# VectorE's loop over the middle chunks laid out as 13 copies

**Profile.** One profiled execution on the slowest core, in us unless ns is written; L12 is line 12 of the kernel. 1 busy time (PEld: TensorE's weight loads), 2 busy tenths in 40 slices (PEclk: granted clock), 3 DMA queues, 4 the chain that ended last, 5 costly groups with the idle time before them and its releaser, 6 DMA issues. The chain is left out here.

```text
span 2324.4 us, 32128 instructions
## 1 busy us (share of the span) xinstructions
PE 2121.8 (91%) x9824; PEld 935.4 (40%) x9824; DVE 1447.0 (62%) x1956; ACT 1483.1 (64%) x1520; POOL 138.8 (6%) x333
## 2 busy tenths in 40 slices
PE   2549999999999999999999999999999999999997
PEld 1223334344444434444443444444344444434332
DVE  6474655857566585756658575675857567583432
ACT  1115666867666686766668666666866666685775
POOL 2010000000000000000000000000000000000000
PEclk9778999999999999999999999999999999999999
DMA  4012242332324233232423324242332424232342
GB/s 102 9 36 84 71 110 84 110 92 91 111 84 122 81 111 93 87 111 87 122 81 110 94 83 112 90 123 79 110 96 82 113 88 125 77 111 88 118 132 82
DMA packets 119720, 220.44 MB, mean 95 GB/s; under 512 B 34496, under 2 KB 64064, under 8 KB 119616
## 3 DMA queue, kind: packets, MB, share of 16 engines
q1 hardware_dynamic: 119616, 219.42, 32.7%
HBM read 164.79 MB, written 20.97 MB: 80 GB/s over the span
## 5 line engine op out<-in xcount | busy, mean ns | idle before, releaser
L578 ACT ACTIVATE g<-hp,b1t 128x1024 f32<-128x1024 f32 x1024 | 1093.2, 1113 | 550.1 <-PE hp L1140 528.1
L1140 PE MATMUL hp<-ts,w1s 128*128 128x512 f32 x2048 | 745.9, 469 | 52.7 <-ACT g L578 47.8
L983 DVE SCALAR_TENSOR_TENSOR cw<-rp,b2t,wbs 128x1024 f32<-128x1024 f32 x256 | 328.4, 1283 | 394.9 <-PE rp L1160 314.1
L1140 PEld LDWEIGHTS hp<-ts,w1s 128*128 128x128 f32 x2048 | 349.5, 189 | 498.4 <-ACT g L578 269.7
L1160 PE MATMUL rp<-g,w 128*32 128x512 f32 x4096 | 508.9, 602 | 24.4 <-DVE comb L990 11.9
L1049 PE MATMUL mp<-c,fwk 128*128 128x512 f32 x512 | 245.2, 603 | 9.2 <-ACT AT L502 4.9
L1089 PE MATMUL mp<-c,fwv 128*128 128x512 f32 x512 | 229.4, 592 | 1.3 <-ACT c L551 1.3
L1160 PEld LDWEIGHTS rp<-g,w 128*32 128x32 f32 x4096 | 101.3, 109 | 279.7 <-issue 241.8
L1089 PEld LDWEIGHTS mp<-c,fwv 128*128 128x128 f32 x512 | 96.8, 189 | 102.1 <-issue 97.2
L1049 PEld LDWEIGHTS mp<-c,fwk 128*128 128x128 f32 x512 | 94.4, 190 | 105.8 <-issue 80.3
L1125 PE MATMUL rp<-cw,stack 128*32 128x512 f32 x1024 | 118.2, 602 | 3.3 <-DVE cw L983 2.8
(11 more groups left out here) (159 smaller groups left out, 1862.5 us busy)
## 6 DMA issues: line engine op xcount, KB each, us to landing
wbs<-wd SPq DMA_DIRECT2D x1024, 128.0 KB, 2.6
ts<-c SPq DMA_DIRECT2D x512, 64.0 KB, 2.0
xt<-in_L_attn_x SPq DMA_DIRECT2D x16, 512.0 KB, 4.2
c<-in_L_attn_x SPq DMA_DIRECT2D x16, 512.0 KB, 4.5
xps<-c SPq DMA_DIRECT2D x16, 512.0 KB, 3.0
xpf<-xps SPq DMA_DIRECT2D x16, 512.0 KB, 4.0
out<-comb SPq DMA_DIRECT2D x16, 512.0 KB, 5.2
wd<-c SPq DMA_DIRECT2D x16, 256.0 KB, 2.8
```

Source lines behind the costliest of these rows:

```text
L578: sc.activation(g[:, i % GS], hp[i % 2][:, :, :], ACT.Gelu, bias=b1t[:, e:e + 1]).then_inc(s["g_ok"], 1)
L983: ve.scalar_tensor_tensor(cw[:, u % CW], rp[:, :, :], b2t[:, gg:gg + 1], wbs[:, i], ALU.add, ALU.mult).then_inc(s["c_ok"], 1)
L1140: t = te.matmul(hp[i % 2][:, h, :], w1s[:, e, :], ts[:, 2 * q + h, :], start=True, stop=True)
```

**Starting point.**

- time, median of 3: 2317.15 us (2316.94 to 2319.96)
- the profiled execution: its own time / its span: 2326.23 us / 2324.4 us
- TensorE busy, share of the span: 2121.8 us, 91%
- VectorE busy: 1447.0 us, 62%
- ScalarE busy: 1483.1 us, 64%
- granted TensorE clock, mean: 0.979
- DMA, mean: 95 GB/s

**Computes.**

```python
x = x + lif(time_mix(layer_norm(x, ln1_s, ln1_b), ...))        # wkv: scan over time; lif: scan over time
x = x + lif(channel_mix(layer_norm(x, ln2_s, ln2_b), ...))     # square(relu(xk @ fWk)) @ fWv, gated
...
h = x @ Wm + bm                                                # the expert layer
w = softmax(h.reshape(-1, 32) @ expert_emb); topw, topi = top_k(w, 2)
hmid = gelu(einsum('td,edi->tei', t, W1) + b1)
eo = einsum('tei,eio->teo', hmid, W2) + b2
out = (take(eo, topi) * topw).sum(axis=1).reshape(...) @ Wo + bo
```

**Modification.** VectorE's loop over the middle chunks becomes a loop of the program that writes the kernel: its body is emitted 13 times, with constants in place of the loop's register. The order of VectorE's instructions, what they compute and what they wait for stay as they are; the loops of TensorE, ScalarE, GpSimd and SyncE stay hardware loops.

```diff
@@ -1005,7 +1005,7 @@
             run(FIRST, mix(0, first=True), prepare_b())
             run(FILL1, mix(1), channel(0, first=True))
             run(FILL2, mix(2), channel(1), experts(0))
-            with dve.Fori(3, NCH) as n:
+            for n in range(3, NCH):
                 run(MERGED, mix(n), channel(n - 1), experts(n - 2), tail(n - 3))
             run(DRAIN1, channel(NCH - 1), experts(NCH - 2), tail(NCH - 3))
             run(DRAIN2, experts(NCH - 1), tail(NCH - 2))
```

**Outcome.** Change in run time: -0.52%.

| | before | 13 copies |
|---|---|---|
| time, median of 5 runs each on one chip | 2319.96 us | 2306.99 us (2306.37 to 2307.61) |
| ratio, 95% interval | 1 | 0.9948 [0.9933, 0.9962] |
| span of the profiled execution | 2324.4 us | 2305.4 us |
| granted TensorE clock, mean | 0.979 | 0.985 |

The kernel is faster by about 12 us (2320 x 0.0052). The two profiled spans differ by 19.0 us, more than the medians do. VectorE's reciprocal at line 837 comes once per chunk and serves as a mark. Up to the third one, the last ahead of the loop, the trace of before took 285.42 us and that of after 282.01 us, at a mean granted clock of 0.86 and 0.89; in the traces of the other runs that stretch is 279.0 to 284.7 us long. The next chunk took 139.82 and 138.15 us, at a clock of 0.98 and 1.00.

A forecast was written before the change was run, and what follows sets the result against it. The prediction took TensorE to bound the loop over the middle chunks. From 2317.15 us it took off at most 11.4 us of wait for comb and added 1.5 us of gelu wait: about 2307 us, range 2297 to 2321 us.

The forecast's parts named there:

- What bounds the loop: In the loop over the middle chunks, TensorE is the limit; removing its wait for comb wins at most 11.4 us.
- The sum: Over the loop: 2317.15 us, less 11.4 us at most, plus 1.5 us returned, gives about 2307 us.
- The part that should return: On TensorE in the loop: 1.5 us of the gain comes back as wait for ScalarE's gelu.
- The total: Whole kernel: 2307 us as likeliest time, range 2297 to 2321 us; faster by over 0.2% at 0.66.
- The way to the other side: Stalls ahead of lines 877 and 983, 1.5 us per copy reaching TensorE: 2325 us; slower by over 0.2% at 0.13.

**Why the prediction was right: the turn stood on TensorE's path.**

The main cause, shown: the jump back of VectorE's loop cost 3.5 us per chunk directly ahead of the operation that frees the tile rp for the next expert matmul, and TensorE, which sets the pace, waited 0.95 us for it. Without the jump the chunk fell from 135.85 to 134.80 us, 12.3 us over the 12 chunks from the loop's first to its last. With the copies kept and 3.5 us of idle work put at that place the kernel took 2322.0 us, no better than before; with the loop kept and its turn moved to where VectorE waits for TensorE anyway it took 2308.8 us, like the copies (2307.0 us, from 2320.0 us). The constants that the copies bring in place of register arithmetic are worth nothing that shows on this path.

- **What bounds the loop.** The prediction had TensorE as the limit, and TensorE's wait for VectorE's tile comb, 11.4 us in 12 waits, as all that the change could win. That wait vanished, and VectorE's busy time did not move (1447.0 to 1448.6 us).
- **The sum.** It took at most 11.4 us off and gave 1.5 us back, 9.9 us in all. Measured over the 12 chunks it is 12.3 us: the wait of 11.4 us is gone, TensorE's wait for the second mix (line 877) rose by 0.6 us (5.3 to 5.9), and TensorE's busy time, whose ends the profile models, reads 1.5 us less (1563.9 to 1562.4). Where those 1.5 us come from stays open.
- **The part that should return.** The prediction let 1.5 us come back as a wait for ScalarE's gelu. That step was wrong: the wait was 44.3 us before and 44.2 us after. ScalarE kept pace with a TensorE that ran a microsecond per chunk earlier.
- **The total.** 2307 us was forecast, 2306.99 us measured. The fit is closer than the terms: the forecast started from 2317.15 us and took 9.9 us off (11.4 less 1.5), while the runs made beside the copies had 2319.96 us for the kernel before, and the ratio gives 12 us. That the two agree to 0.1 us is luck: the start was 2.8 us low, and the gain was taken 2 to 3 us too small.
- **The way to the other side.** The prediction feared stalls of 2.3 and 3.8 us in code met once. Half of its evidence was misread: the 4.01 us "issue" ahead of a combine in the straight chunk 2 was a wait for TensorE. The matmuls it reads ran from 200.30 for 1.06 us, to 201.36, and it started at 201.49. The other half, 3.26 us at a branch, is a real stall; in the 13 copies as given no branch stalled over 1.1 us, so it cost nothing. The danger was real all the same, and as dear as was feared: with idle work added to the copies ahead of the second mix two chunks grew by 1.4 and 1.8 us, each with a stall of 2.2 to 2.4 us, and with the loop kept and its turn moved to a place some 20 us ahead of a branch that branch stalled 3.2 to 3.5 us in each pass, the chunk took 136.95 us and the kernel 2333.2 us. The stall stood in the first pass too, before any jump back, so the nearness of the turn is not its cause.

The TensorE row for the misread stall, from the trace of before:

```profile
200.30 1.06 PE L1160 MATMUL rp<-g,w 128*32 128x512 f32 x8
```

**What to carry to other kernels.**

A hardware loop's turn is an operation with a length (here 3.5 us on VectorE) and a place; if the engine is off the critical path, it is the place that costs. Look at what stands first in the body and who waits for it, and either lay the loop out or begin the body at a label where the engine waits for a slower one, with more idle time than the turn needs. Then read the stalls at every branch again: laying the code out anew took one branch here from 1.0 to 3.4 us, and the kernel from 2320 to 2333 us, though the turn itself was hidden. When an engine shows a long idle time at "issue", look up the end of the operation that produces its input before calling it a stall.

**What the runs showed of the hardware that was not expected.**

- A branch that jumps over a rarely needed block does not have one price. It stood 1.0 us at issue in nearly every place, and 3.2 to 3.5 us in some: once in the straight chunk 2 in all eight traces (3.26 us before, 3.49 us after), in each of 12 passes, the first included, with the loop's turn moved to 20 us ahead of it, and at one copy with idle work added. Three times a stall of 2.1 to 2.4 us stood one or two operations behind a branch.
- 3.5 us of extra work on VectorE cost 1.0 us per chunk directly behind the second mix and, in the chunks without a stall, nothing ahead of it (135.8 against 134.9 us), one operation apart.
